# A decoder layer on eight cores: written-out orders for all engines, the keys' maxima by a bias column, and weights' low parts counted by place

## The chip, the cores and the metric

The kernel runs on the 8 cores of one Trainium2 chip, the same program on each core with its own part of the data. The metric is the device time in microseconds of the slowest core. TensorE (PE) multiplies matrices, its weight loads are shown apart (PEld); VectorE (DVE), ScalarE (ACT) and GpSimd (POOL) work elementwise; SyncE (SP) issues DMAs. Each engine works through its own instructions in order and waits on semaphores that others raise.

## The reference

One pre-norm decoder layer in float32, on 16 sequences of 256 tokens and 128 features:

```python
x = x + attn(layernorm(x))        # 16 heads of 8, causal softmax, inner layernorm, Wo
x = x + xattn(ctx, ctx, layernorm(x))   # one head over 64 context rows
x = x + ffn(layernorm(x))         # 8 experts of 128 -> 512 -> 128, relu

# ffn
logits = xt @ Wr + br
gates = entmax_bisect(logits)     # alpha 1.5, 25 halvings
h = relu(einsum('td,edf->etf', xt, W1) + b1[:, None, :])
y = einsum('etf,efd->etd', h, W2) + b2[:, None, :]
out = einsum('etd,te->td', y, gates)
```

## The kernel before

A core has two sequences of 256 tokens, 512 tokens in all. Each factor of a float32 product is split into a high part and a low part, and a product is three matmuls, low by high, high by high and high by low (lines 496 to 498, and 701, 702 and 704 for the second product of an expert). ScalarE makes most high parts, VectorE the low parts of activations, GpSimd the low parts of the experts' weights w1 and w2, one subtraction of 128x512 for each of the 16 (lines 433 and 438).

The order of every engine is a list of steps (lines 71 to 100 for the written part). A step is a name and a number: T transposes a norm, QK.n makes part n of queries or keys, V the values, MAX the row maxima of scores, SC scores and exponentials, PV the weighted values, S, R and N the statistics, the inverse deviation (GpSimd, line 428) and the normalised tile ln (VectorE, line 914), WO and XO the output projections with their residuals, gwo Wo with gamma in it, kp, vp, ka and vo small products of the context, F1.c and F2.c first and second product of chunk c of the mixture, LG, TH, GV and GT the logits, thresholds and gates, Y.u the weighing of unit u. R.2, N.2, T.2 and WO.0 are the first sequence's inner layernorm and projection, R.4 and T.4 its norm before the cross-attention. On TensorE `@` names the PSUM bank and `+k` asks for k filler matmuls on idle data ahead of the step (line 727). The second part of the mixture is not written out but made by a function, `even_chunks`.

The maxima of the scores are subtracted inside the product of the stacks, by additional rows; a key stack has a one in each of them. For the keys' parts (odd kinds, 8 of the 16 QK steps) line 528 adds these ones by a fourth matmul with one row, `max_rows` by `ones_bf`. ScalarE then writes the high part `part_hi` (line 800) and VectorE the stack, `part_hi` by a column of signs and zeros plus the exact value (line 993, column `LO_Q + kind` of the parameters). QK.1 and QK.3 are keys' parts of the first sequence, QK.2, QK.4 and QK.6 queries'. Some parts of VectorE that matter: `lifted_wo` (step gwo.0, its last instruction is line 962), the context's low part cT.0 (line 940), the parts of hidden values (lines 1057 and 1059), the weighing (lines 1108, 1112 and 1117) and the last weighing (lines 1136 and 1139). Gates come back over a DMA that spreads each expert's row over the partitions (`gate_b`, line 372).

A low part of weights is counted by one semaphore per tensor: expert e waits for e + 1, so low parts are made in the order of the experts.

The hidden values are cut in 48 chunks: units 0 to 5 are half width (256 tokens) with chunks 0 to 23, units 6 to 9 are 512 wide with chunks 24 to 39, units 10 and 11 are 256 wide again with chunks 40 to 47. Each unit is one expert, or half of one, in four chunks. Units 0, 1, 3, 4 and 5 are taken out of PSUM by ScalarE, the others by VectorE.

Of the kernel before, what the change touches and what calls it, by code (L numbers as in the profile page):

```python
# [113 lines left out]
def even_chunks():

    pe, act, dve = [], [], []
    for c in range(EVEN, NC + LAG):
        if c < NC:
            pe.append(f"F1.{c}@{'st'[c % 2]}")
            act.append(f"F1.{c}")  # L120
            dve.append(f"F1.{c}")
        second = c - LAG
        u, fb = CHUNKS[second]
        pe.append(f"F2.{second}" + (f"@{'myW'[u % 3] if u >= 2 * SOLO else 'my'[u % 2]}" if fb == 0 else ""))
        if fb == FB - 1 and u in EARLY:
            act.append(f"Y.{u}")
        dve += [f"Y.{v}" for v in range(len(UNITS) - 1) if WEIGH_AFTER.get(v, FB * v + FB - 1 + LAG) == c]
        if c == LOGITS_AT:
            pe.append("LG.1@w")
            dve.append("LG.1")  # L130
        if c == RESIDUAL_AT:
            pe.append("XT.1@w")
            act.append("XT.1")
        if c == THRESHOLD_AT:
            dve.append("GV.1")
        if c == GATES_AT:
            pe.append("GT.1@w")
            act.append("GT.1")
    return pe, act, dve


for order, chunks in zip((PE_ORDER, ACT_ORDER, DVE_ORDER), even_chunks()):
    order += chunks
# [28 lines left out]
def bass_decoder_layer(nc, x, ctx_t, params, rows, w1, w2, out):  # L172
    ctx = ExitStack()
    with ctx:
        def sb(name, shape, dt=F32):
            return ctx.enter_context(nc.sbuf_tensor(name, shape, dt))
# [42 lines left out]
        ones_bf = sb("ones_bf", [1, S], BF16)  # L219
        max_rows = sb("max_rows", [1, P], BF16)  # L220
# [167 lines left out]
        def _(pool):  # L388
# [359 lines left out]
        def _(act):  # L748
            act.dma_start(par[:, 0:W_V], params[:, 0:W_V]).then_inc(wqk_loaded, 16)
            act.dma_start(row[:, :], rows).then_inc(row_loaded, 16)  # L750

# [43 lines left out]
            def part_high(n):  # L795
# [4 lines left out]
                act.activation(part_hi[:, at % 3, :], one[BANK["QK", n]][:, 0:S], ACT.Copy).then_inc(part_made, 1)  # L800
# [80 lines left out]
        def _(dve):  # L881
# [103 lines left out]

            def part_stacked(n):
# [5 lines left out]
                lo_rows = par[:, LO_Q + kind:LO_Q + kind + 1]  # L992
# [192 lines left out]
```

## Time and profile before

| what | us |
|---|---|
| median of 3 runs (lowest to highest) | 127.11 (127.02 to 127.52) |
| the profiled execution | 126.82 |
| its span on the slowest core (core 3) | 125.0 |
| spans of all cores | 124.1 to 125.0 |
| TensorE busy | 117.3 |
| VectorE busy | 94.5 |
| ScalarE busy | 74.9 |
| GpSimd busy | 43.8 |

The span runs from the first to the last instruction of a core; the profiled execution's time has 1.8 us around it. Busy times are sums over the whole span. An engine that is busy nearly always may still not be what the end waits for: in a stretch where it works at fillers it could wait. So the busy times by stretch and the idle time before an instruction, with who ended it, say more than the totals. Rows are of core 3 where nothing else is said.

### The profile page before, as it was taken

How to read it: one execution, taken by the hardware profiler on the slowest of the kernel's cores; microseconds unless marked ns; L12 is line 12 of the kernel's file. 1: busy time of each engine (PE TensorE's matmuls, PEld its weight loads, DVE VectorE, ACT ScalarE, POOL GpSimd, SP SyncE). 2: the span in 40 equal slices, each digit the busy share in tenths (PEclk: the TensorE clock that was granted, in tenths of full speed). 3: DMA queues.
4: the chain of work that ended last, by engine and by line, in shares of the span. 5: the costliest groups of instructions: out<-in, count | busy, mean ns of one | idle time of the engine just before them, and what ended most of it. 6: DMA issues, size and time to landing. Idle time of an engine off the chain costs nothing.

```text
span 125.0 us, 2581 instructions; the slowest of 8 cores (124.1 to 125.0 us)
## 1 busy us (share of the span) xinstructions
PE 117.3 (94%) x837; PEld 85.1 (68%) x837; DVE 94.5 (76%) x254; ACT 74.9 (60%) x164; POOL 43.8 (35%) x81
## 2 busy tenths in 40 slices
PE   6989999899999999998999999999999999989980
PEld 2357646686555675655559898899788888667960
DVE  1587999994884353536876988889997669999982
ACT  4246739986424648644123948868887677747730
POOL 7592019999991002020231784028810000000000
PEclk9999999999999999999999999999999999999996
DMA  3999993000000000000000000460002610000002
GB/s 85 225 243 316 307 332 125 0 10 3 5 0 0 0 16 0 0 5 0 0 3 0 0 0 8 141 195 0 0 5 87 205 46 0 0 5 3 0 0 84
DMA packets 4415, 7.67 MB, mean 61 GB/s; under 512 B 497, under 2 KB 3122, under 8 KB 4402
## 3 DMA queue, kind: packets, MB, share of 16 engines
q1 hardware_dynamic: 4256, 7.37, 20.1%
q10 hardware_dynamic: 146, 0.13, 0.4%
q8 instruction: 7, 0.11, 0.4%
q14 instruction: 6, 0.05, 0.1%
HBM read 5.07 MB, written 0.26 MB: 43 GB/s over the span
## 4 chain that ended last, share of the span: by engine, by line
PE 49%; DVE 16%; DMA 13%; issue 8%; SPq 6%; ACT 5%; POOL 1%; DVEq 0%
DMA w_in<-w 11%; PE psum L496 6%; PE psum L578 5%; PE psum L498 5%; PE psum L597 5%; PE psum L497 5%; PE psum L571 4%; PE psum L704 4%; DVE h_lo L1059 3%; SPq L372 3%; PE psum L701 3%; PE psum L702 2%; PE psum L554 2%; DVE y_sb L1112 2%; DMA gate_b<-gT 2%
## 5 line engine op out<-in xcount | busy, mean ns | idle before, releaser
L863 ACT ACTIVATE h_f<-psum,par 128x256 f32<-128x256 f32 (+1 forms) x48 | 25.2, 547 | 5.3 <-PE psum L498 4.6
L1059 DVE TENSOR_TENSOR h_lo<-h_f,h_hi 128x256 fp32r<-128x256 f32 (+1 forms) x48 | 23.9, 512 | 2.6 <-ACT h_f L863 1.7
L727 PE MATMUL psum<-idle_bf 128*128 128x512 bf16 x61 | 20.1, 437 | 1.2 <-DVE idle_bf L891 1.2
L862 ACT ACTIVATE h_hi<-psum,par 128x256 fp32r<-128x256 f32 (+1 forms) x24 | 13.2, 549 | 10.0 <-PE psum L498 8.2
L704 PE MATMUL psum<-h_lo,w_hi 128*128 128x256 f32 (+1 forms) x48 | 16.2, 338 | 1.1 <-DVE h_lo L1059 1.1
L1002 DVE TENSOR_REDUCE negmax<-psum 128x4 f32<-128x1024 f32 (+1 forms) x12 | 14.1, 1217 | 3.9 <-PE psum L554 3.9
L814 ACT ACTIVATE prob<-psum 128x768 f32<-128x768 f32 x16 | 12.2, 812 | 7.9 <-PE psum L578 7.9
L496 PE MATMUL psum<-f_t,w_hi 128*128 128x256 f32 (+1 forms) x48 | 16.5, 344 | 0.1
L701 PE MATMUL psum<-h_hi,w_lo 128*128 128x256 f32 (+1 forms) x48 | 15.6, 324 | 0.0
L498 PE MATMUL psum<-f_t,w_hi 128*128 128x256 f32 (+1 forms) x48 | 15.3, 318 | 0.0
L702 PE MATMUL psum<-h_hi,w_hi 128*128 128x256 f32 (+1 forms) x48 | 15.3, 318 | 0.0
L497 PE MATMUL psum<-f_t,w_lo 128*128 128x256 f32 (+1 forms) x48 | 15.2, 317 | 0.0
L428 POOL TENSOR_TENSOR rstd<-var_eps,minus_half 128x2 f32<-128x2 f32 x8 | 5.7, 710 | 26.1 <-DVE var_eps L908 25.9
L438 POOL TENSOR_TENSOR w_lo<-w_in,w_hi 128x512 fp32r<-128x512 f32 x8 | 10.0, 1268 | 7.9 <-ACT w_hi L842 7.9
L704 PEld LDWEIGHTS psum<-h_lo,w_hi 128*128 128x128 f32 x48 | 9.0, 188 | 4.0 <-DVE h_lo L1059 3.3
L727 PEld LDWEIGHTS psum<-idle_bf 128*128 128x128 bf16 x61 | 6.0, 108 | 7.6 <-issue 3.5
L433 POOL TENSOR_TENSOR w_lo<-w_in,w_hi 128x512 fp32r<-128x512 f32 x8 | 10.1, 1280 | 0.0
L496 PEld LDWEIGHTS psum<-f_t,w_hi 128*128 128x128 f32 x48 | 9.0, 188 | 1.1 <-issue 0.3
L701 PEld LDWEIGHTS psum<-h_hi,w_lo 128*128 128x128 f32 x48 | 9.0, 188 | 0.9 <-DVE h_hi L1057 0.2
L498 PEld LDWEIGHTS psum<-f_t,w_hi 128*128 128x128 f32 x48 | 9.0, 188 | 0.7
L497 PEld LDWEIGHTS psum<-f_t,w_lo 128*128 128x128 f32 x48 | 9.0, 188 | 0.7
L702 PEld LDWEIGHTS psum<-h_hi,w_hi 128*128 128x128 f32 x48 | 9.1, 189 | 0.6
(199 smaller groups left out, 237.4 us busy)
## 6 DMA issues: line engine op xcount, KB each, us to landing
w_in<-w SPq DMA_DIRECT2D x8, 512.0 KB, 12.0
gate_b<-gT SPq DMA_DIRECT2D x16, 128.0 KB, 2.4
par<-params SPq DMA_DIRECT2D x1, 411.0 KB, 5.8
x_t<-x SPq DMA_DIRECT2D x1, 256.0 KB, 3.5
out<-acc SPq DMA_DIRECT2D x2, 128.0 KB, 1.7
par<-params ACTq DMA_DIRECT2D x1, 128.0 KB, 3.7
c_t<-ctx_t SPq DMA_DIRECT2D x1, 64.0 KB, 5.6
stacks<-nm SPq DMA_DIRECT2D x4, 16.0 KB
```

Of the source, the lines that this page charges most:

```text
L496: pe.matmul(dst, w[0], m[1], start=start, stop=False)
L497: pe.matmul(dst, w[1], m[0], start=False, stop=False)
L498: return pe.matmul(dst, w[0], m[0], start=False, stop=stop)
L701: pe.matmul(dst, w2_lo[:, k, :], h_hi[:, c % HB, t], start=(fb == 0), stop=False)
L702: pe.matmul(dst, w2_hi[:, k, :], h_hi[:, c % HB, t], start=False, stop=False)
L704: last = pe.matmul(dst, w2_hi[:, k, :], h_lo[:, c % HB, t], start=False, stop=(fb == FB - 1))
L727: pe.matmul(one[b], idle_bf[:, 0:P], idle_bf[:, :], start=True, stop=True)
L814: act.activation(pair_of_heads(n), wide[BANK["SC", n]][:, :, 0:3 * P], ACT.Exp)\
L862: act.activation(h_hi[:, c % HB, t], src, ACT.Relu, bias=bias).then_inc(hhi_made[True], 1)
L863: act.activation(h_f[:, c % HB, t], src, ACT.Relu, bias=bias).then_inc(free[BANK["F1", c]], 1)
L1002: dve.tensor_reduce(negmax[:, tile, :].rearrange("p (j g) -> p j g", g=NG)[:, j:j + 2, gs], wide[BANK["MAX", n]].rearrange("p j (g s) -> p ...
L1059: dve.tensor_tensor(h_lo[:, c % HB, t], h_f[:, c % HB, t], h_hi[:, c % HB, t], ALU.subtract)\
```

## The change

The diff has three parts.

First, the ones of the keys' stacks. The fourth matmul (line 528), the memset of `ones_bf` and GpSimd's copy of `max_rows` go. A column `max_col` (128x1) is loaded by a third DMA on ScalarE's queue, ScalarE adds it as a bias when it takes a key's part out of PSUM, and VectorE adds it once to the keys' column of signs (new step `lok.0`, tile `lo_k`), so that the stack comes out as before.

```diff
-                last = three(dst[:, 0:S], w, two(z, tokens(b)), stop=(kind == 0))
-                if kind == 1:
-                    pe.wait_ge(max_rows_made, 2)
-                    last = pe.matmul(dst[:, 0:S], max_rows[:, :], ones_bf[:, :], start=False, stop=True)
-                return last
+                return three(dst[:, 0:S], w, two(z, tokens(b)))
...
+            act.dma_start(max_col[:, :], rows[0:1, R_ONES:N_ROWS].rearrange("o (p e) -> (o p) e", e=1)).then_inc(max_col_loaded, 16)
...
-                act.activation(part_hi[:, at % 3, :], one[BANK["QK", n]][:, 0:S], ACT.Copy).then_inc(part_made, 1)
+                dst, src = part_hi[:, at % 3, :], one[BANK["QK", n]][:, 0:S]
+                if part_of(n)[2] == 1:
+                    act.wait_ge(max_col_loaded, 16)
+                    ins = act.activation(dst, src, ACT.Identity, bias=max_col[:, 0:1])
+                else:
+                    ins = act.activation(dst, src, ACT.Copy)
+                ins.then_inc(part_made, 1)
...
+            def max_rows_of_keys(_):
+                dve.wait_ge(par_loaded, 16)
+                dve.wait_ge(max_col_loaded, 16)
+                dve.tensor_tensor(lo_k[:, :], par[:, LO_K:LO_K + 1], max_col[:, :], ALU.add).then_inc(lo_k_made, 1)
...
-                lo_rows = par[:, LO_Q + kind:LO_Q + kind + 1]
+                if kind == 1:
+                    dve.wait_ge(lo_k_made, 1)
+                lo_rows = lo_k[:, 0:1] if kind == 1 else par[:, LO_Q:LO_Q + 1]
```

Second, low parts of weights are counted by their place in an order, one semaphore for each tensor and engine, so that they may be made in any order of experts, by GpSimd or by VectorE. VectorE's order has none of them.

```diff
+        def weights_split(eng, name, e):
+
+            by, steps = ("dve", DVE_STEPS) if any(s[0:2] == (name, e) for s in DVE_STEPS) else ("pool", POOL_STEPS)
+            eng.wait_ge(w_made[name, by], place(steps, name, e))
...
-                pool.wait_ge(w_hi["w1"], n + 1)
+                pool.wait_ge(w_hi["w1"], place(ACT_STEPS, "w1", n))
```

Third, `even_chunks` goes and all orders are written out to the end, with many steps at other places and fillers at others. GpSimd's order, the shortest, and two pieces of VectorE's:

```diff
 POOL_ORDER = """
-R.0 R.1 masks.0 w2.0 w1.0 w2.1 w1.1 w1.2 w1.3 w2.2 w1.4 w1.5 w2.3 w2.4 w1.6 w2.5 w2.6 w2.7 w1.7 R.2 R.4 R.3
-R.6 R.5 TH.0 R.7 TH.1
+R.0 R.1 masks.0 w1.3 w1.0 w2.0 w2.4 w2.1 w1.2 w1.5 w1.1 w1.7 w1.6 w2.2 w2.3 w2.6 R.2 w1.4 w2.5 w2.7 R.4 R.3 R.6
+R.5 TH.0 R.7 TH.1
...
-S.0 S.1 N.0 wqk.0 T.0 w4.0 N.1 QK.0 QK.6 QK.3 wr.0 QK.1 QK.2 xwq.0 QK.7 QK.5 QK.4 MAX.2 cT.0 MAX.3 MAX.5 MAX.1
+S.0 S.1 N.0 wqk.0 T.0 w4.0 N.1 QK.0 lok.0 QK.3 QK.6 QK.1 wr.0 QK.2 xwq.0 QK.7 QK.5 QK.4 cT.0 MAX.2 MAX.3 MAX.5
...
+F1.25 F1.26 F1.27 F1.28 F1.29 F1.30 F1.31 Y.3 Y.4 Y.5 F1.32 F1.33 F1.34 Y.6 F1.35 Y.7 F1.36 F1.37 F1.38 Y.8
+F1.39 F1.40 F1.41 F1.42 Y.9 F1.43 F1.44 F1.45 F1.46 F1.47 Y.10
```

On TensorE, of what the prediction speaks of: QK.3 comes before QK.6 and QK.2 before QK.4; MAX.2 before V.0; fillers are added on QK.6, QK.5 and QK.13 and one on PV.1; those on SC.3, vo.0 and SC.15 go. On ScalarE, V.0 and w1.3 come before the first high part of w2, then w2.1, w2.0, w1.4 and T.1, w2.2, w2.3, w1.5, w2.4. On VectorE kp.0 moves ahead of gwo.0 and vo.0 ahead of BT.0.

GpSimd, from its last memset to the inverse deviations, before:

```order
L420 MEMSET cp 128x512
L438 TENSOR_TENSOR w2_lo<-w2_in,w2_hi 128x512
L433 TENSOR_TENSOR w1_lo<-w1_in,w1_hi 128x512
L438 TENSOR_TENSOR w2_lo<-w2_in,w2_hi 128x512
L433 TENSOR_TENSOR w1_lo<-w1_in,w1_hi 128x512 x3
L438 TENSOR_TENSOR w2_lo<-w2_in,w2_hi 128x512
L433 TENSOR_TENSOR w1_lo<-w1_in,w1_hi 128x512 x2
L438 TENSOR_TENSOR w2_lo<-w2_in,w2_hi 128x512 x2
L433 TENSOR_TENSOR w1_lo<-w1_in,w1_hi 128x512
L438 TENSOR_TENSOR w2_lo<-w2_in,w2_hi 128x512 x3
L433 TENSOR_TENSOR w1_lo<-w1_in,w1_hi 128x512
L428 TENSOR_TENSOR rstd<-var_eps,minus_half 128x2 x5
```

and now:

```order
L398 MEMSET cp 128x512
L411 TENSOR_TENSOR w1_lo<-w1_in,w1_hi 128x512 x2
L417 TENSOR_TENSOR w2_lo<-w2_in,w2_hi 128x512 x3
L411 TENSOR_TENSOR w1_lo<-w1_in,w1_hi 128x512 x5
L417 TENSOR_TENSOR w2_lo<-w2_in,w2_hi 128x512 x3
L406 TENSOR_TENSOR rstd<-var_eps,minus_half 128x2
L411 TENSOR_TENSOR w1_lo<-w1_in,w1_hi 128x512
L417 TENSOR_TENSOR w2_lo<-w2_in,w2_hi 128x512 x2
L406 TENSOR_TENSOR rstd<-var_eps,minus_half 128x2 x4
```

Of the 16 subtractions, 13 now stand ahead of the third inverse deviation (R.2) and three behind it, ahead of the fourth (R.4).

TensorE in the first parts of queries and keys (QK.6, QK.3, QK.1), before:

```order
L496 MATMUL psum<-z,wst 128x256
L497 MATMUL psum<-z,wst 128x256
L498 MATMUL psum<-z,wst 128x256
L496 MATMUL psum<-z,wst 128x256
L497 MATMUL psum<-z,wst 128x256
L498 MATMUL psum<-z,wst 128x256
L528 MATMUL psum<-ones_bf,max_rows 128x256
L496 MATMUL psum<-z,wst 128x256
L497 MATMUL psum<-z,wst 128x256
L498 MATMUL psum<-z,wst 128x256
L528 MATMUL psum<-ones_bf,max_rows 128x256
```

and now (QK.3, then the filler and QK.6, QK.1):

```order
L476 MATMUL psum<-z,wst 128x256
L477 MATMUL psum<-z,wst 128x256
L478 MATMUL psum<-z,wst 128x256
L702 MATMUL psum<-idle_bf 128x512
L476 MATMUL psum<-z,wst 128x256
L477 MATMUL psum<-z,wst 128x256
L478 MATMUL psum<-z,wst 128x256
L476 MATMUL psum<-z,wst 128x256
L477 MATMUL psum<-z,wst 128x256
L478 MATMUL psum<-z,wst 128x256
```

The matmul of `max_rows` behind every key's part is gone, and a filler stands between the second and the third part.

VectorE where the gates come in (chunks 30 and 31, units 3 to 5), before:

```order
L1057 CAST h_hi<-h_f 128x512
L1059 TENSOR_TENSOR h_lo<-h_f,h_hi 128x512
L1108 TENSOR_TENSOR y_sb<-y_sb,gate_b 128x256
L1117 TENSOR_TENSOR acc<-acc,y_sb 128x256
L1059 TENSOR_TENSOR h_lo<-h_f,h_hi 128x512
L1108 TENSOR_TENSOR y_sb<-y_sb,gate_b 128x256
L1117 TENSOR_TENSOR acc<-acc,y_sb 128x256
L1057 CAST h_hi<-h_f 128x512
L1059 TENSOR_TENSOR h_lo<-h_f,h_hi 128x512
L1108 TENSOR_TENSOR y_sb<-y_sb,gate_b 128x256
L1117 TENSOR_TENSOR acc<-acc,y_sb 128x256
```

and now:

```order
L1058 CAST h_hi<-h_f 128x512
L1060 TENSOR_TENSOR h_lo<-h_f,h_hi 128x512 x2
L1109 TENSOR_TENSOR y_sb<-y_sb,gate_b 128x256
L1118 TENSOR_TENSOR acc<-acc,y_sb 128x256
L1109 TENSOR_TENSOR y_sb<-y_sb,gate_b 128x256
L1118 TENSOR_TENSOR acc<-acc,y_sb 128x256
L1109 TENSOR_TENSOR y_sb<-y_sb,gate_b 128x256
L1118 TENSOR_TENSOR acc<-acc,y_sb 128x256
```

The low part of chunk 31 moves from behind unit 3's weighing to ahead of it, and units 3, 4 and 5 follow each other. At the end of the same order, before:

```order
L1057 CAST h_hi<-h_f 128x256
L1059 TENSOR_TENSOR h_lo<-h_f,h_hi 128x256
L1112 SCALAR_TENSOR_TENSOR y_sb<-psum,par,gate_b 128x256
L1117 TENSOR_TENSOR acc<-acc,y_sb 128x256
L1059 TENSOR_TENSOR h_lo<-h_f,h_hi 128x256
L1136 SCALAR_TENSOR_TENSOR y_sb<-psum,par,gate_b 128x256
L1139 TENSOR_TENSOR acc<-acc,y_sb 128x256
```

and now:

```order
L1058 CAST h_hi<-h_f 128x256
L1060 TENSOR_TENSOR h_lo<-h_f,h_hi 128x256 x2
L1113 SCALAR_TENSOR_TENSOR y_sb<-psum,par,gate_b 128x256
L1118 TENSOR_TENSOR acc<-acc,y_sb 128x256
L1138 SCALAR_TENSOR_TENSOR y_sb<-psum,par,gate_b 128x256
L1141 TENSOR_TENSOR acc<-acc,y_sb 128x256
```

The low part of the last chunk (47) moves from behind unit 10's weighing to ahead of it.

## Rows read from the trace of the kernel before

**Rows 1.** The page, part 1: busy us of each engine (share of span) and instructions.

```profile
PE 117.3 (94%) x837; PEld 85.1 (68%) x837; DVE 94.5 (76%) x254; ACT 74.9 (60%) x164; POOL 43.8 (35%) x81
```

**Rows 2.** Busy time by stretch: engines' busy us (xcount), then clock, DMA share, GB/s.

```profile
29.10:51.40 22.30, 22.17 (x224) 13.69 (x223) 12.01 (x24) 12.57 (x21) 9.65 (x9) 1.00 0.01 3
101.30:121.50 20.20, 19.29 (x101) 15.38 (x99) 19.60 (x41) 12.65 (x24) 0.00 (x0) 1.00 0.00 1
```

**Rows 3.** Timeline, VectorE: start, us, engine line op out<-in xcount [idle before <-releaser].

```profile
11.29 0.48 DVE L993 SCALAR_TENSOR_TENSOR stacks<-part_hi,par,psum 128x256 fp32r<-128x256 f32 x1 [0.20 <-ACT part_hi L800]
12.19 0.48 DVE L993 SCALAR_TENSOR_TENSOR stacks<-part_hi,par,psum 128x256 fp32r<-128x256 f32 x1 [0.41 <-ACT part_hi L800]
...
13.15 0.29 DVE L951 TENSOR_TENSOR xwq<-par,tilt 128x128 fp32r<-128x128 f32 x1
...
15.16 1.22 DVE L1002 TENSOR_REDUCE negmax<-psum 128x4 f32<-128x1024 f32 x1
```

**Rows 4.** Chain that ended last, in order of time: start us, us, what.

```profile
19.98 1.56 ACT w_hi L837 x3
...
25.27 0.21 PE psum L528
25.48 0.33 PE psum L496
...
26.82 0.16 PE psum L496
```

**Rows 5.** Groups by form, ScalarE: line op names shapes xcount | busy us, mean ns.

```profile
L863 ACT ACTIVATE h_f<-psum,par 128x256 f32<-128x256 f32 x32 | 14.4, 477 | 4.1 <-PE psum L498 4.0
...
L800 ACT ACTIVATE part_hi<-psum 128x256 fp32r<-128x256 f32 x16 | 5.7, 385 | 3.0 <-PE psum L498 1.9 <-PE psum L528 1.1
```

**Rows 6.** Timeline, ScalarE, first activation, and first w2 part.

```profile
4.49 0.94 ACT L755 ACTIVATE wst<-par 128x384 fp32r<-128x384 f32 x2 [1.41 <-DMA par<-params]
...
17.53 0.63 ACT L842 ACTIVATE w_hi<-w_in 128x512 fp32r<-128x512 f32 x1 [2.79 <-DMA w_in<-w]
```

**Rows 7.** Timeline, VectorE, the low part on line 962.

```profile
23.34 1.26 DVE L962 TENSOR_TENSOR wo<-gwo,wo 128x128 fp32r<-128x128 f32 x1
```

**Rows 8.** Timeline, GpSimd, three low parts of weights in a row.

```profile
21.93 3.80 POOL L433 TENSOR_TENSOR w_lo<-w_in,w_hi 128x512 fp32r<-128x512 f32 x3
```

**Rows 9.** Timeline, TensorE's weight loads, behind line 962.

```profile
24.65 0.19 PEld L496 LDWEIGHTS psum<-z,wst 128*128 128x128 f32 x1 [0.71 <-DVE wo L962]
```

**Rows 10.** Timeline, TensorE: SC.0, and the filler behind SC.3's neighbours.

```profile
29.12 0.39 PE L571 MATMUL psum<-ident_bf,causal 128*128 128x256 bf16 x2
...
34.61 0.39 PE L727 MATMUL psum<-idle_bf 128*128 128x512 bf16 x1
34.84 0.38 PE L571 MATMUL psum<-ident_bf,causal 128*128 128x256 bf16 x2
```

**Rows 11.** Timeline, VectorE: ln of N.2.

```profile
48.32 0.60 DVE L914 TENSOR_SCALAR ln<-att,mv,rstd 128x128 f32<-128x128 f32 x2 [0.80 <-POOL rstd L428]
```

**Rows 12.** Timeline, TensorE: transposes of T.2.

```profile
49.07 0.41 PE L506 MATMUL psum<-ident,ln 128*128 128x128 f32 x2
```

**Rows 13.** Timeline of core 1, VectorE: ln of N.1.

```profile
9.47 0.91 DVE L914 TENSOR_SCALAR ln<-x_t,mv,rstd 128x128 f32<-128x128 f32 x2
```

**Rows 14.** Timeline of core 1, GpSimd: the memset of v_t.

```profile
8.42 1.80 POOL L417 MEMSET v_t<- 128x2048 f32 x1
```

**Rows 15.** Timeline, VectorE: gate_b's wait, chunk 31, and the last weighing.

```profile
101.32 0.42 DVE L1108 TENSOR_TENSOR y_sb<-y_sb,gate_b 128x256 f32<-128x256 f32 x1 [1.02 <-DMA gate_b<-gT]
...
102.12 0.68 DVE L1059 TENSOR_TENSOR h_lo<-h_f,h_hi 128x512 fp32r<-128x512 f32 x1
102.73 0.42 DVE L1108 TENSOR_TENSOR y_sb<-y_sb,gate_b 128x256 f32<-128x256 f32 x1
...
121.95 0.48 DVE L1136 SCALAR_TENSOR_TENSOR y_sb<-psum,par,gate_b 128x256 f32<-128x256 f32 x1 [0.48 <-PE psum L704]
```

**Rows 16.** Timeline, TensorE's weight loads: the last one.

```profile
121.52 0.19 PEld L704 LDWEIGHTS psum<-h_lo,w_hi 128*128 128x128 f32 x1 [0.77 <-DVE h_lo L1059]
```

More of the change, by code:

```diff
@@ new lines @@
+T.2@m SC.13@t SC.14@w WO.0@m PV.2@T+1 SC.15@w T.4@t+1 PV.3@s XS.0@T BT.3@y BT.2@W PT.0@S XO.0@T+4 T.3@s+3
+WO.1@T+5 XT.0@w+1 T.6@t+1 LG.0@S+5 F1.0@w F1.1@t T.5@S F1.2@y F1.3@w F1.4@m XS.1@s+2 F2.0@T+8 F1.5@y F2.1
+F1.6@m+1 PT.1@s F2.2 F2.3 F1.7@W XO.1@w F2.4@S+14 F2.5 F1.8@t F1.9@y F2.6 F1.10@W+1 GT.0@s T.7@w F1.11@m F2.7
+F2.8@T+14 F1.12@s F2.9 F1.13@t F2.10 LG.1@y F2.11 F1.14@s F1.15@t F2.12@y+1 XT.1@w F1.16@s F2.13 F1.17@t F2.14
+F1.18@s F2.15 F1.19@t F1.20@s F2.16@m F2.17 F1.21@W F1.22@s F2.18 F1.23@w F2.19 F2.20@y F1.24@W+1 F1.25@t F2.21
@@ L100 @@
 """.split()
-EVEN = FB * SOLO
 EARLY = (0, 1, 3, 4, 5)
-WEIGH_AFTER = {0: EVEN + 4, 1: EVEN + 5, 2: EVEN + 6, 3: EVEN + 18, 4: EVEN + 19, 5: EVEN + 20, 6: EVEN + 21}
-LOGITS_AT, RESIDUAL_AT, THRESHOLD_AT, GATES_AT = EVEN + 1, EVEN + 3, EVEN + 11, EVEN + 14
 def hi_by_act(c):
     return c % 2 == 1
[L114 to L143, printed above, removed]
 def step(entry):
@@ L218, in bass_decoder_layer @@
         causal = sb("causal", [P, NG, P], BF16)
-        ones_bf = sb("ones_bf", [1, S], BF16)
-        max_rows = sb("max_rows", [1, P], BF16)
+        max_col = sb("max_col", [P, 1])
+        lo_k = sb("lo_k", [P, 1])
         ones_row = sb("ones_row", [1, P])
@@ L431, in w1_rest @@
             def w1_rest(n):
-                pool.wait_ge(w_hi["w1"], n + 1)
-                pool.tensor_tensor(w1_lo[:, n, :], w1_in[:, n, :], w1_hi[:, n, :], ALU.subtract).then_inc(w_made["w1"], 1)
+                pool.wait_ge(w_hi["w1"], place(ACT_STEPS, "w1", n))
+                pool.tensor_tensor(w1_lo[:, n, :], w1_in[:, n, :], w1_hi[:, n, :], ALU.subtract)\
+                    .then_inc(w_made["w1", "pool"], 1)
             def w2_rest(n):
                 k = slice(FB * n, FB * (n + 1))
-                pool.wait_ge(w_hi["w2"], n + 1)
-                pool.tensor_tensor(w2_lo[:, k, :], w2_in[:, k, :], w2_hi[:, k, :], ALU.subtract).then_inc(w_made["w2"], 1)
+                pool.wait_ge(w_hi["w2"], place(ACT_STEPS, "w2", n))
+                pool.tensor_tensor(w2_lo[:, k, :], w2_in[:, k, :], w2_hi[:, k, :], ALU.subtract)\
+                    .then_inc(w_made["w2", "pool"], 1)
             def sum_of_eight(dst, src, many):
@@ L984, in norm_lo, with w1_rest, w2_rest @@
                                          op0=ALU.add, op1=ALU.subtract).then_inc(free[BANK["T", n]], 1)
+            def w1_rest(n):
+                dve.wait_ge(w_hi["w1"], place(ACT_STEPS, "w1", n))
+                dve.tensor_tensor(w1_lo[:, n, :], w1_in[:, n, :], w1_hi[:, n, :], ALU.subtract)\
+                   .then_inc(w_made["w1", "dve"], 1)
+            def w2_rest(n):
+                k = slice(FB * n, FB * (n + 1))
+                dve.wait_ge(w_hi["w2"], place(ACT_STEPS, "w2", n))
+                dve.tensor_tensor(w2_lo[:, k, :], w2_in[:, k, :], w2_hi[:, k, :], ALU.subtract)\
+                   .then_inc(w_made["w2", "dve"], 1)
+            def max_rows_of_keys(_):
+                dve.wait_ge(par_loaded, 16)
+                dve.wait_ge(max_col_loaded, 16)
+                dve.tensor_tensor(lo_k[:, :], par[:, LO_K:LO_K + 1], max_col[:, :], ALU.add).then_inc(lo_k_made, 1)
             def part_stacked(n):
```

52 lines of the change are left out of this document (27 added, 25 removed).

## The prediction

> **What bounds the kernel now.** Read the page's head first: TensorE is busy 117.3 us, 94% of the span [rows 1]. That share does not make it the limit everywhere, so the next view is the busy time in stretches [rows 2]: from 29.1 to 51.4 TensorE has 22.17 of 22.30 us, so there only its own work counts; from 101.3 to 121.5 VectorE has 19.60 of 20.20 and TensorE waits for it; its clock stood at 1.00, its upper level (2.4 GHz), in all these stretches. Before 29 us a chain through all engines sets the pace, and I read it in order of time: VectorE waits twice for ScalarE's part of a query or key [rows 3], stands 1.26 us in one subtraction, and TensorE's weight load waits 0.71 us for that [rows 7, 9]. The profiled execution took 126.82 us, 1.8 more than the span and 0.29 less than the median of 127.11; the sum is made against 126.82 and 0.29 is added at the end. A measurement of this kernel can tell about 0.5% (0.64 us) from no change.
>
> **Keys' maxima by a bias column.** Eight matmuls of line 528 go. In the chain each takes TensorE 0.21 us, and the matmul behind it 0.33 where others take 0.12 to 0.16 [rows 4]: about 0.4 in all. In exchange ScalarE's copy of a key becomes an activation with a bias; the nearest rows are 385 ns without and 477 ns with a bias of a tile of the same size, so 0.09 each [rows 5]. VectorE gets one 128x1 addition, between nothing (VectorE waits soon after it) and the 0.29 us of line 951's 128x128 form [rows 3]; I take 0.2, since its width is small. GpSimd loses a small memset and the copy of the 128 numbers, ahead of its large memset, where nothing waits for it. The new DMA is issued on ScalarE's queue ahead of its first activation, and ScalarE sat 1.41 us there waiting for the parameters [rows 6], so the issue is hidden as long as it takes less than that. Its landing is not shown: it is wanted only at about 9.5, nearly eight us after its issue. I take nothing, and up to 0.5 for the range.
>
> **Start to the first score (29.12).** VectorE waited 0.20 and 0.41 us ahead of its fourth and fifth combination (parts 1 and 2) [rows 3]. Two key matmuls fewer stand in front of part 2 (2 x 0.4), part 4's three (3 x 0.12) go behind it and one filler of 0.23 is added: TensorE has it 0.9 earlier. VectorE can use only its 0.61 of waiting, less 0.2 for the new addition: 0.4. Behind this VectorE is continuous until line 962: six maxima from 15.16 on [rows 3], with the context's low part (cT.0) only changing places with the first of them, then T.1's low part, two small steps and the subtraction on line 962. Its operands are 128x128; the same form took 0.29 on line 951 [rows 3] and here 1.26, and it ended at 24.60, 0.15 after one of GpSimd's chained subtractions (started at 21.93, three in 3.80 us, so boundaries at 23.20 and 24.45) [rows 7, 8]. So it was held by GpSimd, and it ends again just behind a boundary of GpSimd's chain, wherever VectorE arrives. That chain moves. w1.3, w1.0 and w2.0 come first, then GpSimd waits for w2.4's high part, now the ninth thing that ScalarE does after w2 landed (17.53, then high parts of 0.52 us each, and T.1 with 0.3 between them [rows 4, 6]): at about 21.6. Its boundaries are then 22.85 and 24.1; VectorE comes to line 962 at 23.34 - 0.4 = 22.94 and goes through at 24.1 + 0.15 = 24.25, 0.35 earlier than before. Were it there 0.1 earlier, it would get through at 22.85.
>
> Afterwards TensorE goes through the second sequence's parts, 24.65 to 29.12 [rows 9, 10]. Three of the removed matmuls stand here, 3 x 0.4, and a filler of 0.23 comes in: its own work would end 4.47 - 1.2 + 0.23 = 3.5 after 24.3, at 27.8. But a part's bank comes free only when VectorE has combined it, up to 0.48 us each [rows 3], with two steps on nm in front; part 12 so waits for part 11 to about 25.5, and part 13 and V.1 end at about 28.2. I take SC.0 0.95 earlier than 29.12; bounds 0.5 (the subtraction ends where it did, and VectorE bounds the rest) and 1.4 (it gets through at 22.85).
>
> **Scores to T.2.** TensorE is continuous here. A filler after SC.3 goes, one after PV.1 replaces one after vo.0: 0.23 saved (34.61 to 34.84) [rows 10]. Sum so far: -1.18.
>
> **GpSimd's order around R.2.** All 16 low parts stood ahead of R.2. Now w1.4, w2.5 and w2.7 stand behind it. R.2 itself is not delayed: what is queued behind it on GpSimd is those three, 3 x 1.25 us, and R.4, whose variance comes only after T.2, WO.0 and the statistics. But VectorE's ln of N.2 waits for R.2 (0.80 us [rows 11]) and starts the moment it ends, and so together with w1.4. What two such instructions do to each other stands in the first stage of core 1: a pair of ln of the same form, usual 0.60, took 0.91, and ended 0.16 us after GpSimd's memset did (8.42 + 1.80 = 10.22) [rows 13, 14]. So I expect N.2's pair to end about 0.15 after w1.4's end: R.2's end + 1.24 + 0.15, against + 0.6 now. That is 0.75 later. TensorE has an order of its own behind T.2 (two scores and WO.0), and T.2 started 0.15 after ln's end without a wait [rows 11, 12], so nearly all is exposed: +0.74. If the second of the pair is also caught, by w2.5, it is 1.24 more; if VectorE gets in first, zero. I take the middle, since in that row both of the pair came out behind one boundary.
>
> The Trainium skill has this as a rule (SBUF — State Buffer, Who interferes with whom): a tensor_scalar in a two-port mode and a GpSimd instruction exclude each other, whoever issues first has the ports for its whole length; an instruction with two SBUF inputs is excluded by GpSimd's reads. Core 1's rows agree [rows 13, 14], and so does line 962's [rows 7]. By that rule the whole 0.74 is lost here, and a gain from the order of GpSimd alone isn't there.
>
> **From T.2 to the gates.** Fillers come and go (three more than before in sum), and chunks move a place up. The chains of ln, T, WO, statistics and R, and in the gates GpSimd's small steps to the thresholds, set the times, and TensorE fills what they leave. I cost it at nothing; bounds -0.4 and +0.4 (about two fillers of 0.23).
>
> **The last 25 us.** VectorE waits 1.02 us for gate_b at 101.32 [rows 15], with chunk 31 still to be done behind Y.3. Now chunk 31 stands ahead: its low part, 0.60 us in the row's pitch (102.12 to 102.73) [rows 15], lies in that wait. From there VectorE is continuous, so this is worth 0.60. At the end the order was Y.10 and then the low part of chunk 47; TensorE's last load waited 0.77 for it, and VectorE then 0.48 for TensorE [rows 15, 16]. With chunk 47 ahead of Y.10 its low part starts where Y.10 did, TensorE ends beside Y.10, and the last weighing follows directly: 0.48 idle gone. The two do not hide each other: -1.08; bounds -0.6 and -1.3.
>
> **Sum.** -0.95 - 0.23 + 0.74 - 1.08 = -1.52: 125.3 in the profiled execution, 125.6 as a median.
>
> **Rivals.**
> (a) No contention at N.2: the 0.74 falls away, 124.85. For it: VectorE's ln starts at the same moment as GpSimd's next. Against: GpSimd's own steps follow each other with no gap (three in 3.80 [rows 8]). 0.24.
> (b) Both ln are caught: +1.24 on the forecast, 126.85. For it: three subtractions stand in a row behind R.2. 0.12.
> (c) The front gains less, its VectorE order being no longer fed, or a tail that follows gate_b's landing: half of 2.26 stays, 126.7. 0.12.
> (d) Slower. GpSimd's first subtraction (w1.3) now no longer waits for w2's arrival: ScalarE makes its high part at about 14.5 and it runs from about 15.05 to 16.3, while VectorE's cT.0, a subtraction like line 962's, is due at 15.16 - 0.4 = 14.76, done by 15.0 [rows 3]. If cT.0 comes after GpSimd has begun, it is held for up to 1.27 like line 962, ahead of all six maxima: +1.2. With (b) this is -1.52 + 1.24 + 1.2 = +0.9, 128.0. It decides when cT.0 is over 0.3 us later, or w1.3 0.3 us earlier, than I reckon. Alone it gives 126.8. With both 0.06; alone 0.04.
> (e) TensorE's clock falls to its lower level, 1.2 GHz, in the new wait before T.2, and each us of TensorE's work then takes one more; with 1 to 2 us of such work 126.6 to 127.6. The wait at 24.65 [rows 9] is followed by a stretch at 1.00 [rows 2], so 0.03.
> The forecast itself has 0.39.
>
> **How the numbers follow.** Faster by over 0.5% means below 126.47: forecast, (a) and half of (c) (its sizes spread around 126.7): 0.69. Within: (b), (d) alone, the rest of (c), (e): 0.25. Slower (above 127.75): (d) with (b), 0.06. The range takes in (a) with a good tail and (b), (c), and stops short of (d) with (b): 124.6 to 127.2.
>
> **What would show it.** Right: SC.0 at about 28.2 on the slowest core; line 962's subtraction still over 1 us long and ending 0.15 behind a GpSimd end; N.2's pair of ln lasting about 1.4 us and TensorE waiting 0.7 before T.2; chunk 31's low part before Y.3 and no wait of 0.77 at the end. Wrong: an ln pair of 0.60 us beside w1.4; a cT.0 longer than 0.5; gate_b landing later against TensorE's progress than now, so that the wait ahead of Y.3 stays at 1 us.

## The result, and the profile after

The changed kernel takes 130.06 us (median of 4 runs, 129.67 to 130.47), the kernel before on the same chip 127.31. The ratio is 1.0203, its interval 1.0137 to 1.0268: slower by 2%, where 125.6 us and a gain had been forecast. The profiled execution took 130.01 us, with a span of 128.2 us on the slowest core, which is now core 4. (Times are medians of all executions; ratios, and counts of cores where nothing else is said, use undisturbed executions alone.)

The head of the page, before the detail: the busy times and the granted clock in 40 slices of the span.

```profile
span 128.2 us, 2573 instructions; the slowest of 8 cores (126.5 to 128.2 us)
...
PE 117.5 (92%) x832; PEld 86.1 (67%) x832; DVE 96.5 (75%) x255; ACT 75.5 (59%) x164; POOL 43.0 (34%) x79
...
PEclk9999999999999995558999999999999999999998
```

TensorE's busy time has hardly moved against [rows 1], although eight matmuls are gone and only three fillers came in (837 and 832 instructions). The clock row has a hole of four slices, in which matmuls take longer. That is where to read. Busy time by stretch on core 4 (columns as in [rows 2]):

```profile
44.00:47.70 3.70, 3.70 (x34) 2.25 (x32) 2.51 (x11) 2.79 (x5) 1.13 (x2) 1.00 0.00 0
47.70:49.90 2.20, 0.08 (x4) 0.00 (x0) 2.09 (x2) 0.24 (x1) 2.20 (x3) 0.68 0.00 0
49.90:58.50 8.60, 8.56 (x59) 5.22 (x59) 2.35 (x9) 2.71 (x4) 1.73 (x2) 0.50 0.00 0
58.50:62.00 3.50, 3.44 (x47) 2.35 (x45) 0.94 (x3) 1.89 (x5) 0.00 (x0) 0.97 0.03 5
```

TensorE stands still for 2.2 us, and then works for 8.6 us at a granted clock of 0.50, its lower level (1.2 GHz): 59 matmuls, where 47 took 3.5 us after it. The mean of 0.68 says that the clock fell inside the wait, about 1.4 us before its end. Who stops it is in the timelines of VectorE, GpSimd and TensorE. VectorE's ln of N.2, which answers to [rows 11]:

```profile
47.30 2.49 DVE L897 TENSOR_SCALAR ln<-att,mv,rstd 128x128 f32<-128x128 f32 x2 [0.80 <-POOL rstd L406]
```

GpSimd beside it: R.2, then w1.4, then w2.5 and w2.7 together in one row:

```profile
46.57 0.69 POOL L406 TENSOR_TENSOR rstd<-var_eps,minus_half 128x2 f32<-128x2 f32 x1 [12.78 <-DVE var_eps L891]
47.22 1.26 POOL L411 TENSOR_TENSOR w_lo<-w_in,w_hi 128x512 fp32r<-128x512 f32 x1
48.45 2.48 POOL L417 TENSOR_TENSOR w_lo<-w_in,w_hi 128x512 fp32r<-128x512 f32 x2
```

TensorE, T.2 (answers to [rows 12]) and the first matmuls of WO.0:

```profile
49.94 0.66 PE L486 MATMUL psum<-ident,ln 128*128 128x128 f32 x2 [2.16 <-DVE ln L897]
...
52.73 0.48 PE L476 MATMUL psum<-wo,t_t 128*128 128x128 f32 x1
53.01 0.41 PE L477 MATMUL psum<-wo,t_t 128*128 128x128 f32 x1
```

The pair of ln took 0.60 before and takes 2.49 now, on each of the eight cores (2.49 or 2.50). w1.4 ended at 48.48, w2.5 at about 49.7, and the pair at 49.79, 0.1 behind. So the first ln was held by w1.4 and the second by w2.5 (the row gives the pair as one; the experiments with no and with one subtraction behind R.2 bear this out). Then everything on TensorE is slow: a 128x128 matmul of WO.0 takes 0.41 where it took 0.27 before.

Where the start of the kernel ("the front" from here on) and its end stand, on core 4: VectorE at line 945 (962 before, [rows 7]), and at the end (answers to [rows 15]).

```profile
14.74 0.28 DVE L923 TENSOR_TENSOR cT<-c_t,cT 128x128 fp32r<-128x128 f32 x1
...
22.89 1.13 DVE L945 TENSOR_TENSOR wo<-gwo,wo 128x128 fp32r<-128x128 f32 x1
...
105.58 0.42 DVE L1109 TENSOR_TENSOR y_sb<-y_sb,gate_b 128x256 f32<-128x256 f32 x1
...
124.30 0.48 DVE L1113 SCALAR_TENSOR_TENSOR y_sb<-psum,par,gate_b 128x256 f32<-128x256 f32 x1
124.81 0.43 DVE L1118 TENSOR_TENSOR acc<-acc,y_sb 128x256 f32<-128x256 f32 x1
125.15 0.48 DVE L1138 SCALAR_TENSOR_TENSOR y_sb<-psum,par,gate_b 128x256 f32<-128x256 f32 x1
```

No wait is left ahead of Y.3 or of the last weighing.

The loss can be divided over the kernel by the starts of the same steps on one core. Core 3 is shown, since the rows of before are of core 3; "chunk 24" is the end of its low part, "last" the start of the last weighing.

| core 3, us | SC.0 | T.2 | T.4 | chunk 24 | last |
|---|---|---|---|---|---|
| before | 29.12 | 49.07 | 54.51 | 93.17 | 121.95 |
| after | 27.38 | 49.13 | 57.09 | 95.91 | 123.42 |
| change of the piece | -1.74 | +1.80 | +2.52 | +0.16 | -1.27 |

The sum is +1.47. Of the first piece 0.25 is data that arrived earlier (VectorE's first combination starts at 9.40 instead of 9.65). Core 3 had its clock back at about 55.7, core 4 only at 58.7; on core 4 the piece from T.2 to T.4 is 8.90 us long and not 7.96. The same account of core 4 is -0.61, +1.81, +3.45, +0.17 and -1.32, together +3.50. The two slowest cores, 4 and 7, are the two whose clock stays down longest.

### The profile page after: what moved, and what is told of

The parts are those of the page before. It is cut to its first block, busy times and chain, and to the rows that moved or that the text cites. A ratio compares the mean times of both kernels' runs of the same rounds, so it can differ in the third digit from the quotient of the medians.

```text
span 128.2 us, 2573 instructions; the slowest of 8 cores (126.5 to 128.2 us)
## 1 busy us (share of the span) xinstructions
PE 117.5 (92%) x832; PEld 86.1 (67%) x832; DVE 96.5 (75%) x255; ACT 75.5 (59%) x164; POOL 43.0 (34%) x79
## 4 chain that ended last, share of the span: by engine, by line
PE 66%; DVE 20%; ACT 4%; DMA 3%; issue 3%; POOL 2%; ACTq 0%; DVEq 0%
PE psum L476 10%; PE psum L478 7%; PE psum L477 7%; PE psum L572 5%; PE psum L676 5%; PE psum L679 5%; DVE negmax L1003 5%; PE psum L677 5%; PE psum L553 4%; PE psum L702 4%; DMA x_t<-x 3%; PE psum L546 3%; PE psum L486 3%; PE psum L529 2%; DVE ln L897 2%
## 5 line engine op out<-in xcount | busy, mean ns | idle before, releaser
L702 PE MATMUL psum<-idle_bf 128*128 128x512 bf16 x64 | 20.7, 415 | 2.2 <-DVE idle_bf L874 1.2
L476 PE MATMUL psum<-f_t,w_hi 128*128 128x256 f32 (+1 forms) x48 | 17.2, 358 | 0.1
L679 PE MATMUL psum<-h_lo,w_hi 128*128 128x256 f32 (+1 forms) x48 | 15.6, 325 | 0.0
L478 PE MATMUL psum<-f_t,w_hi 128*128 128x256 f32 (+1 forms) x48 | 15.2, 318 | 0.0
```

The costliest lines, as they stand in the source:

```text
L476: pe.matmul(dst, w[0], m[1], start=start, stop=False)
L478: return pe.matmul(dst, w[0], m[0], start=False, stop=stop)
L679: last = pe.matmul(dst, w2_hi[:, k, :], h_lo[:, c % HB, t], start=False, stop=(fb == FB - 1))
L702: pe.matmul(one[b], idle_bf[:, 0:P], idle_bf[:, :], start=True, stop=True)
```

## The experiments

**Where the three low parts stand.** The theory is that the whole loss comes from w1.4, w2.5 and w2.7 behind R.2, first because they hold ln, then because the clock falls. The rival theory is one of the other moved steps. In the changed kernel the three go ahead of R.2:

```diff
-w2.2 w2.3 w2.6 R.2 w1.4 w2.5 w2.7 R.4
+w2.2 w2.3 w2.6 w1.4 w2.5 w2.7 R.2 R.4
```

> The changed kernel with w1.4, w2.5 and w2.7 made ahead of R.2 instead of behind it; nothing else. Theory A (the loss is all the three subtractions behind R.2: they hold N.2's pair of ln for 2.49 us, TensorE waits 2.16 us and its granted clock then stands at 0.50 for 7 to 10 us): the pair of ln takes 0.60 us, no clock of 0.50 in the middle, and the time is 124.7 to 125.4. Theory B (the loss is elsewhere, in other moved steps, with the clock falling for another reason): 128 to 130.

Measured: 126.03 us, ratio to before 0.9829 (0.9749 to 0.9909). VectorE, then TensorE on its slowest core:

```profile
49.00 0.60 DVE L897 TENSOR_SCALAR ln<-att,mv,rstd 128x128 f32<-128x128 f32 x2 [0.80 <-POOL rstd L406]
```

```profile
49.75 0.41 PE L486 MATMUL psum<-ident,ln 128*128 128x128 f32 x2 [0.28 <-DVE ln L897]
```

The pair is 0.60 again on all cores. The times expected of this experiment and the next three were made against the 127.31 us of before; on the chip of these runs before took 128.46. So the ratio is what compares: on 127.31 it gives 125.1 here, and 132.4, 129.2 and 126.8 for the next three, each in the range expected by the theory (as absolute times, this one, the third and the fourth lie 0.6 or 0.7 above it). The place of three instructions turns 2% slower into 1.7% faster.

The other way round, in the kernel before, with the last three low parts behind R.2 and nothing else touched:

```diff
-w2.5 w2.6 w2.7 w1.7 R.2 R.4 R.3
+w2.5 R.2 w2.6 w2.7 w1.7 R.4 R.3
```

> The kernel before with its last three low parts (w2.6, w2.7, w1.7) behind R.2; nothing else. Theory A: the pair of ln takes about 2.5 us, TensorE waits about 2 us for it, the clock falls to 0.50 behind that wait: 127.3 + 1.9 + 3 to 4, 132 to 133. Theory B: 127.3 to 128.

Measured: 132.85 us, ratio 1.0398 (1.0306 to 1.0489). VectorE's pair, and TensorE by stretch, on its slowest core:

```profile
49.94 2.50 DVE L914 TENSOR_SCALAR ln<-att,mv,rstd 128x128 f32<-128x128 f32 x2 [0.80 <-POOL rstd L428]
```

```profile
50.50:52.60 2.10, 0.07 (x3) 0.05 (x1) 1.94 (x2) 0.22 (x1) 2.10 (x3) 0.80 0.00 0
52.60:60.00 7.40, 7.02 (x52) 4.54 (x53) 2.35 (x9) 2.67 (x4) 1.68 (x2) 0.50 0.00 0
```

Nearly the same wait (2.03 us) and the same clock, in a kernel that has nothing else of the change. The cause is shown from both sides.

**One behind instead of three.** Only w1.4 stays behind R.2:

```diff
-w2.6 R.2 w1.4 w2.5 w2.7 R.4
+w2.6 w2.5 w2.7 R.2 w1.4 R.4
```

> The changed kernel with only w1.4 behind R.2, w2.5 and w2.7 ahead of it. If each of the two ln is held by one GpSimd subtraction, one subtraction can hold one of them (or both at once): the pair takes about 1.4 us, TensorE waits about 1 us. If a wait of this length also lowers the clock: 128 to 129.5. If the clock stays at 1.00: 125.6 to 126.2, which is what had been forecast for the change.

Measured: 130.13 us, ratio 1.0151 (1.0076 to 1.0226). VectorE, GpSimd, TensorE and the stretches of core 2:

```profile
47.92 1.53 DVE L897 TENSOR_SCALAR ln<-att,mv,rstd 128x128 f32<-128x128 f32 x2 [0.81 <-POOL rstd L406]
```

```profile
47.85 1.27 POOL L411 TENSOR_TENSOR w_lo<-w_in,w_hi 128x512 fp32r<-128x512 f32 x1
```

```profile
49.60 0.66 PE L486 MATMUL psum<-ident,ln 128*128 128x128 f32 x2 [1.20 <-DVE ln L897]
```

```profile
48.40:49.60 1.20, 0.01 (x2) 0.03 (x1) 1.05 (x2) 0.17 (x1) 0.71 (x1) 0.71 0.00 0
49.60:59.00 9.40, 9.40 (x62) 5.62 (x62) 2.35 (x9) 3.40 (x5) 0.70 (x1) 0.50 0.00 0
```

This is the case that the forecast had taken for the change: both ln come out behind one subtraction, 0.93 us late (0.74 had been forecast), the pair ending 0.33 behind w1.4 (49.45 against 49.12). And it is still slower than before. At this place a wait of 1.20 us brings the clock down for as long as one of 2.16; the mean granted clock of 23 of 24 cores is under 0.985. So even if both ln had come out behind one subtraction, as was forecast, the time would not have been the forecast one.

**The wait filled.** Nine fillers go ahead of T.2; the three low parts stay behind R.2:

```diff
-T.2@m SC.13@t
+T.2@m+9 SC.13@t
```

> The changed kernel with 9 filler matmuls ahead of T.2, about 2 us of work in the wait; the three subtractions stay behind R.2. The pair of ln still takes 2.49 us and T.2 starts when it did (49.1 to 49.9). Theory A1 (most of the loss is the clock, which falls because TensorE stood idle): clock stays at 1.00, 126 to 126.8. Theory A2 (the wait itself is the loss, the clock costs little): 129 to 130.

Measured: 127.46 us, ratio 0.9961 (0.9903 to 1.002). The stretch of the wait, and T.2, which no longer waits, on its slowest core:

```profile
48.00:50.40 2.40, 2.40 (x14) 1.05 (x13) 2.40 (x2) 0.57 (x1) 2.40 (x3) 1.00 0.00 0
50.40:59.00 8.60, 8.32 (x105) 5.48 (x104) 3.14 (x13) 4.46 (x8) 1.88 (x2) 1.00 0.00 0
```

The pair of ln takes 2.50 as before, T.2 comes no earlier, and the clock stays at 1.00: 105 matmuls in 8.6 us where the changed kernel did 59. No core of 32 is under 0.985. Set side by side, the ratios 0.983 (e1), 0.996 (e4) and 1.020 (the change) split the loss: 1.3% is the wait, 2.4%, some 3 us, is the clock behind it. Each ratio is known to 0.6 or 0.8%, so each share to about 1%; that the clock costs more than the wait agrees with the account by steps.

**The bias column alone.** The orders are all those of before, with lok.0 put behind QK.0:

```diff
-last = pe.matmul(dst[:, 0:S], max_rows[:, :], ones_bf[:, :], start=False, stop=True)
+ins = act.activation(dst, src, ACT.Identity, bias=max_col[:, 0:1])
```

> The kernel before with the keys' ones by a bias column and nothing moved (all orders of before; the step lok.0 added behind QK.0). Theory A (the eight matmuls cost 0.4 us each where TensorE or the wait for ScalarE's parts bounds): about 0.4 less up to the maxima and 0.5 less up to SC.0, ratio 0.992 to 0.996. Theory B (TensorE gets more idle time in the first 30 us, and its granted clock falls there on some core, as one core of e1_all_ahead showed): ratio 1.00 to 1.01.

Measured: 128.68 us over 12 executions, ratio 1.003 (0.9987 to 1.0074). Both theories hold at once. A core whose mean clock is 0.985 or more has a median span of 124.15 us against 124.8 before, so 0.65 is gained there. But 16 of 64 cores fall below that (of the kernel before 5 of 256, and none of the 160 that ran beside e5), and those have 125.9; each execution has at least one among its eight. Without leaving any execution out it is 26 of 96 against 11 of 240 of the kernel before that ran beside it. (A mean under 0.985 is over 3.7 us at the lower level, (1 - 0.985) x 125 x 2, the last microseconds behind TensorE's last matmul included; shorter falls aren't in the count.) Where such a fall lies, core 5 of e1_all_ahead's profiled execution shows, with a mean of 0.986:

```profile
22.00:26.00 4.00, 2.29 (x15) 1.68 (x13) 3.00 (x9) 3.97 (x10) 4.00 (x4) 1.00 0.02 8
26.00:29.50 3.50, 3.50 (x19) 3.31 (x17) 1.90 (x5) 1.48 (x4) 3.50 (x4) 0.53 0.01 2
```

TensorE is busy 2.29 of 4 us there, waiting for line 945 and for VectorE's combinations, and then does 19 matmuls in 3.5 us; core 7 of the same execution was busy 2.94 us in that stretch, kept 1.00 and did 27. In e5's own profiled execution, one of its longer ones with 130.04 us, cores 1 and 5 fall at the same place, at about 25.4. But idle time alone doesn't decide it there. Core 5, then core 7:

```profile
20.00:24.00 4.00, 2.95 (x20) 1.91 (x18) 3.31 (x7) 4.00 (x10) 4.00 (x5) 1.00 0.02 6
24.00:28.00 4.00, 3.50 (x16) 3.08 (x17) 3.14 (x10) 2.80 (x8) 4.00 (x4) 0.67 0.03 10
```

```profile
20.00:24.00 4.00, 2.96 (x21) 2.06 (x19) 3.49 (x6) 4.00 (x10) 4.00 (x5) 1.00 0.04 13
24.00:28.00 4.00, 3.47 (x25) 3.07 (x25) 3.60 (x11) 3.61 (x11) 4.00 (x4) 1.00 0.03 10
```

Core 7 was as idle as core 5 and kept its clock. So it is shown that the edit makes falls more frequent, and that on cores without one it gains 0.65. That it does so because the eight matmuls had filled time in which TensorE waits is the likely reason, but argued.

**VectorE's order at the gates and at the end.** Each is set back to that of before in e1_all_ahead:

```diff
-F1.30 F1.31 Y.3 Y.4 Y.5 F1.32 F1.33 F1.34 Y.6 F1.35 Y.7
+F1.30 Y.3 F1.31 Y.4 F1.32 Y.5 F1.33 Y.6 F1.34 Y.7 F1.35
```

> e1_all_ahead with VectorE's order of before where the gates come in: Y.3, F1.31, Y.4, F1.32, Y.5, F1.33, Y.6, F1.34, Y.7, F1.35. Theory A (chunk 31 lay in the wait for gate_b, 0.6 us): the wait of 0.8 to 1.0 us for gate_b is back, 0.5 to 0.9 us more than e1_all_ahead. Theory B (the wait for gate_b has gone for another reason, as GT.1 stands elsewhere on TensorE and ScalarE): no wait, within 0.2 us of e1_all_ahead.

```diff
-F1.46 F1.47 Y.10
+F1.46 Y.10 F1.47
```

> e1_all_ahead with Y.10 ahead of F1.47 on VectorE, as before. Theory A: TensorE's last weight load waits 0.7 to 0.8 us for chunk 47's low part again and the last weighing 0.5 for TensorE: 0.4 to 0.6 us more than e1_all_ahead. Theory B (TensorE is not the later one at the end): within 0.1.

Measured: ratios 0.989 (0.9824 to 0.9956) and 0.9918 (0.9862 to 0.9974), too wide against e1's to tell half a microsecond. The traces do, by the piece from chunk 24 to the last weighing: 28.65 to 28.87 us on the cores of before, 27.5 on every core of e1. With the gates' order set back it takes 28.17 to 28.62, so 0.66 to 1.11 more than in e1. VectorE waits for gate_b on three cores only, 0.20 to 0.42 us, where on all cores of before it waited 0.90 to 1.13 (GT.1's new place is the likely reason). But on every core TensorE's weight load then waits for VectorE; core 3:

```profile
110.58 0.19 PEld L679 LDWEIGHTS psum<-h_lo,w_hi 128*128 128x128 f32 x1 [0.76 <-DVE h_lo L1060]
```

Its last load there starts 27.45 us after chunk 24 instead of 26.79: 0.66. With the end's order set back the two waits of before return, TensorE's and then VectorE's (core 3):

```profile
121.26 0.19 PEld L679 LDWEIGHTS psum<-h_lo,w_hi 128*128 128x128 f32 x1 [0.78 <-DVE h_lo L1060]
```

```profile
121.68 0.48 DVE L1138 SCALAR_TENSOR_TENSOR y_sb<-psum,par,gate_b 128x256 f32<-128x256 f32 x1 [0.48 <-PE psum L679]
```

The piece takes 27.95 us on every core, 0.43 more than in e1. The edit at the end is worth what was forecast (0.48), the one at the gates that (0.60) or more.

**Tries at a better version.** xwq.0 goes out of VectorE's front, and ScalarE makes its parts QK.7 and QK.4 ahead of w1.1 and w1.2 (VectorE's part of the diff is shown):

```diff
-QK.2 xwq.0 QK.7 QK.5 QK.4 cT.0 MAX.2
+QK.2 QK.7 QK.5 QK.4 cT.0 MAX.2
...
-MAX.8 MT.1 ka.0 vo.0
+MAX.8 xwq.0 MT.1 ka.0 vo.0
```

> e1_all_ahead with VectorE's step xwq.0 (five instructions, 1.4 us, wanted only by ka.0 at about 39) moved from ahead of QK.7 to behind MAX.8, and ScalarE's parts QK.7 and QK.4 ahead of w1.1 and w1.2. Theory A (VectorE is continuous from there to line 945, so its work is the bound): the first maximum starts 1.2 to 1.4 earlier and SC.0 0.6 to 1.3 earlier, 0.6 to 1.2 us less than e1_all_ahead. Theory B (ScalarE's parts or GpSimd's boundary at line 945 take the place): within 0.4.

Measured: ratio 0.9872 (0.9799 to 0.9946), no gain on e1 that these intervals can show. Counted from VectorE's first combination the maxima begin 0.4 us earlier and not 1.2, since VectorE now waits for ScalarE's part (0.80 us on core 1). Then e1 once more with two variants beside it on one chip:

> e1_all_ahead once more, as the base of the two beside it and for more executions. Faster than before by 1.0 to 2.0%; of its cores some 5 to 15 in 100 show a mean granted clock under 0.985, with a span 2 to 3 us longer.

```diff
-T.2@m SC.13@t
+T.2@m+2 SC.13@t
```

> e1_all_ahead with two fillers ahead of T.2, where TensorE waits 0.28 us for ln and where the clock of some cores of e6, e7 and e8 fell. Theory A (the clock falls behind idle TensorE time, even a short one): no core falls there, the time is 0.2 us more at most on a core whose clock stays, and the median is 0.3 to 1.0 less than e1's. Theory B (the falls there have nothing to do with this wait): as e1, or 0.2 more.

```diff
-QK.11@m QK.9@y QK.15@w QK.12@m QK.14@y QK.8@t QK.10@s QK.13@w+1
+QK.11@m QK.9@t+3 QK.15@y QK.12@m QK.14@w QK.8@t QK.10@s QK.13@y+1
```

> e9_t2_fillers with QK.9 in bank t and three fillers ahead of it, QK.15 and QK.13 in bank y and QK.14 in bank w, so that TensorE has work while VectorE is held in line 945. Theory A (the other falls come from the idle time behind gwo.0): cores under 0.985 are gone or nearly so, and the median is 0.3 to 1.0 less than that of e9. Theory B: the wait moves to QK.15 unchanged and nothing is gained.

| kernel | us | ratio to before | interval |
|---|---|---|---|
| e11_all_ahead_again | 126.40 | 0.9815 | 0.9717 to 0.9912 |
| e9_t2_fillers | 126.22 | 0.9826 | 0.9748 to 0.9904 |
| e10_front_banks | 125.78 | 0.9803 | 0.9729 to 0.9878 |

The three can't be told apart, so whether fillers in the short waits pay stays open. T.2 no longer waits in e9 and e10, and no core falls there in their profiled executions. In e10 the wait for line 945 becomes one for VectorE's combinations, 0.3 to 1.2 us on the weight load: it has moved, as theory B had it. The one core of e10's profiled execution under 0.985 fell ahead of both places, between 8 and 12 us. All three, and e1, beat the kernel before and the changed one.

## Why the prediction was wrong, step by step

**The step that failed** is the one on GpSimd's order around R.2, and with it the range. It said that of the three outcomes (no ln held, both behind one subtraction, both held one after the other) the middle was to be taken, "since in that row both of the pair came out behind one boundary". e3 has one subtraction behind R.2 and gives the middle case (1.53 us); the change has three and gives the third (2.49 on every core). The text had the fact that decides it, three subtractions in 3.80 us without a gap [rows 8], and used it against rival (a); rival (b) names the three in a row and got 0.12. The size of (b) was right too: the pair is 1.89 longer than before, 0.74 + 1.24 = 1.98 forecast, and the piece from SC.0 to T.2 grew by 1.80.

The row it relied on was also one core's [rows 13, 14]. There the pair ended 0.16 behind the memset, but in e3, where both are held to the end of one subtraction, it ends 0.33 behind it. So core 1's row hardly shows both of a pair held together. And core 0 of the same execution shows the pair at 1.08 us, ending 0.08 behind the memset of cp, two instructions further on in GpSimd's order:

```profile
8.87 1.08 DVE L914 TENSOR_SCALAR ln<-x_t,mv,rstd 128x128 f32<-128x128 f32 x2
```

```profile
9.31 0.56 POOL L420 MEMSET cp<- 128x512 f32 x1
```

The memset of v_t had ended at 9.17 there. So a pair that is held beyond the end of one GpSimd instruction stood in the trace of before.

The Trainium skill (SBUF — State Buffer, Who interferes with whom) says that between a VectorE instruction in a two-port mode and a GpSimd instruction whoever issues first has the shared ports for its whole length, and the other fully blocks. Applied to each ln by itself, with a GpSimd instruction always on the ports, it lets the first go at 48.48 and the second at 49.7. The trace agrees, with the pair's end at 49.79.

**The larger miss is rival (e), the clock.** It was priced at 1 to 2 us and 0.03, because a wait of the weight load of 0.71 us [rows 9] (0.52 on the matmul itself) had been followed by a clock of 1.00. That row bounds waits of its own length and place, no more, and the stretch that was named for it [rows 2] begins only at 29.10. A wait of 0.74, let alone 1.98, was outside what these rows showed, and the text gave its effect as if it were known. It measured +2.52 us on core 3 and +3.45 on core 4 from T.2 to T.4. In addition (b) and (e) were treated as separate cases, though at this place the one brings the other. With the forecast's other terms they are -1.5 + 1.2 + 3.5, about 3.2 over before, which is the profiled execution's 130.01. That the sum comes out so close is partly luck: on core 4 the front gave less than forecast (-0.61) and the end more (-1.32).

**The front, -0.95:** the size is right as a mean and differs widely by core. SC.0 is 0.90 earlier as the mean of the eight cores, 1.74 on core 3 (1.5 without the earlier data, above the bound of 1.4) and 0.61 on core 4 (0.8 without data that came 0.21 later), whose line 945 took 1.13 us. On core 4 that line ends as was worked out, just behind one of GpSimd's boundaries: a subtraction ended at 23.88 and line 945 at 24.02, where 24.1 and 24.25 had been forecast. (w2.4's high part is the eighth thing that ScalarE does after w2 landed, not the ninth; the 21.6 holds, 21.4 was measured on core 4.) That the gain can't be had alone was not foreseen: on its own (e5) the removal of the matmuls gains 0.65 on a core and loses it by the clock.

**Scores to T.2, -0.23:** -0.1, from e1's core 3 (19.87 for 19.95), where T.2 now waits 0.27 for ln: TensorE has 0.35 less to do, and VectorE's chain sets the end. **T.2 to the gates, nothing:** +0.16 on core 3, within the bounds. **The last 25 us, -1.08:** -1.27 on core 3, of which e6 and e7 show 0.66 and 0.43 there. The first of these was put down to the wait for gate_b alone. Five of e6's cores have no such wait and lose 0.66 to 0.85 all the same, while TensorE's weight load waits 0.76 for VectorE; so a good part of it is VectorE's order against TensorE's products.

**Rival (d)**, cT.0 behind w1.3: did not come; cT.0 takes 0.28 at 14.74, which was the time worked out, and GpSimd begins w1.3 at 15.21. **Rival (a)** is what e1 realises: ratio 0.983, which on 127.31 is 125.1, where it was forecast at 124.85 (e1 has no subtraction beside ln).

## What to carry to other kernels

Before work is queued on GpSimd behind a step that VectorE waits for, look at what VectorE does the moment that step ends. Where GpSimd's instructions follow each other without a gap, each VectorE instruction that shares its ports can lose one whole GpSimd instruction: two ln lost 0.93 us beside one subtraction and 1.89 beside three. Look at such a pair on all cores before one row is taken for the rule. Price a new wait of TensorE by its length and by what its clock may do behind it; where the trace has no such wait at such a place, the second price is unknown and belongs in the range. And ask of matmuls that look like waste whether they stand where TensorE would else be idle.

## What the runs showed of the hardware that was not expected

Ahead of T.2, a wait of 1.20 us (e3) brought the granted clock to 0.50 as surely as one of 2.16 us (the change): 23 of 24 cores and 32 of 32 have a mean under 0.985. By the clock of the stretches it stayed down for 6.8 us or for 10.2 us, nothing between: in the profiled executions of e2, e3 and the change 10.2 on eight cores and 6.8 on the other sixteen, though TensorE was then nearly always busy.

The length of a wait doesn't decide it. In the front, a matmul behind the low part of Wo waited 1.17 us on e5's core 5, and the clock fell; on core 7 of the same execution it waited 1.19 us, and the clock stayed at 1.00 (their stretches stand with e5). Of the 20 waits of 0.8 us or more at that place in the profiled executions, four were followed by a fall, three of them in the executions of e5 and e8, which were among the longer ones.

Ahead of T.2 even a wait of 0.27 us was sometimes followed by a fall, on 4 of 40 cores in the profiled executions of e1, e6, e7, e8 and e11. In e7_end_order, core 2 and core 5 in the same execution, with the same wait ahead of T.2 (47.54 and 47.55):

```profile
47.50:54.00 6.50, 6.08 (x44) 4.22 (x49) 1.75 (x7) 2.71 (x4) 0.59 (x1) 0.50 0.00 0
```

```profile
47.50:54.00 6.50, 6.20 (x78) 3.96 (x82) 2.47 (x10) 3.95 (x7) 0.69 (x1) 1.00 0.00 0
```

What sets the two cores apart was not found. e5's core 1 had a fall at 49.4 too, where no wait stands ahead of T.2. e9's two fillers in that wait left 2 of 40 cores under 0.985, against 1 of 56 for e1 without them, so whether this short wait has to do with the falls stays open.
